# Layer 2 attention: the experts' four tiles at other places of the batch period, and layer 3's transposes, logits and powers behind the last values

### Which function is being tuned?

```python
    x = x + s * g                                   # end of layer 1; x is (8, 512, 128)
    xn = _layernorm(x, axis=-1)
    s = _L2_attn_ref(xn, L2_attn_Wq, L2_attn_Wk, L2_attn_Wv, L2_attn_Wo)
    g = _silu(_L2_ffn_ref(xn, L2_ffn_gate_w, L2_ffn_gate_b, L2_ffn_expert_w, L2_ffn_expert_b))
    x = x + s * g
    xn = _layernorm(x, axis=-1)                     # layer 3 begins
...
        scores = jnp.einsum('bhqd,bhkd->bhqk', q, k) / jnp.sqrt(jnp.float32(D))
        p = jax.nn.softmax(scores, axis=-1)
        o = jnp.einsum('bhqk,bhkd->bhqd', p, v)
        o = o.transpose(0, 2, 1, 3).reshape(B, S, D)
        return o @ Wo
...
        # _L2_ffn_ref: top 2 of 8 gates, dense experts
        logits = jnp.einsum('bsd,ed->bse', x, gate_w) + gate_b
...
        expert_out = jnp.einsum('bsd,edo->bseo', x, expert_w) + expert_b
        out = jnp.einsum('bseo,bse->bso', expert_out, gate_score)
...
        # _L3_attn_ref, a scan whose state matrix A (32x32) is applied by its powers A^1, A^2, A^4, ...
        def step(h, xt):
            h = h @ A.T + xt * Bv
            return (h, h @ Cv)
...
        # _L3_ffn_ref, the router
        logits = jnp.dot(x.astype(jnp.float32), router_w)
```

### Which lines change?

The four expert tiles move from offsets 21, 23, 27, 29 to 22, 28, 34, 38, the gates' transposes from -1 to 8, and what feeds and reads them (gate DMAs, GpSimd's gating, tanh) moves along; `wo` moves by one. In the tail the statistics of layer 3 come in every half step instead of every second, from h = 248; transposes and logits wait until h = 261, after the last values tile. The eight squarings leave the pipeline: they run after the last batch's logits, in bank 6, and ScalarE instead of VectorE copies them. GpSimd clears the pad tiles only when the last norm is written.

```diff
@@ -969,8 +969,8 @@
     TILES = HALF * 2
     NH, NTILE = HALF * NB, TILES * NB
     H0, H1 = -LEAD - 38, NH + LEAD + 20
-    OFF = {"xnT": -22, "q": -21, "qs": -19, "k": -17, "ks": -14, "lg": -12, "v": -6, "gT": -1, "m0": 9, "m1": 17,
-           "f0": 21, "f1": 23, "m2": 25, "f2": 27, "f3": 29, "m3": 33, "wo": LEAD + 50}
+    OFF = {"xnT": -22, "q": -21, "qs": -19, "k": -17, "ks": -14, "lg": -12, "v": -6, "gT": 8, "m0": 9, "m1": 17,
+           "f0": 22, "m2": 25, "f1": 28, "m3": 33, "f2": 34, "f3": 38, "wo": LEAD + 51}
     LATE = ("q", "qs", "k", "ks", "f0", "f1", "f2", "f3")
     place = {nb: i for i, (h, nb) in enumerate(sorted(
         (HALF * b + off, (n, b)) for n, off in OFF.items() for b in range(NB)))}
@@ -979,11 +979,13 @@
         b, rest = divmod(h + LEAD - off, HALF)
         return b if rest == 0 and 0 <= b < NB else None
 
-    TAIL, LATER = NH - LEAD + 1, NB - 1
-
-    def tail_at(h, off, n=LATER):
-        b, rest = divmod(h - TAIL - off, 2)
-        return b if rest == 0 and 0 <= b < n else None
+    TAIL, LATER, DONE = NH - LEAD + 9, NB - 1, NH + 5
+
+    def tail_at(h, off):
+        return h - TAIL - off if 0 <= h - TAIL - off < LATER else None
+
+    def done_at(h, off):
+        return h - DONE - off if 0 <= h - DONE - off < LATER else None
 
     def pair_at(h):
         return range(2 * h, 2 * h + 2) if 0 <= h < NH else range(0)
@@ -1125,23 +1127,13 @@
                         mm(misc[:, 0:D], gx[q][:, e * P:(e + 1) * P], M["l2_w"][:, e * D:(e + 1) * D],
                            start=(e == 0), stop=False)
                     mm(misc[:, 0:D], w8T[:, q * P:(q + 1) * P], M["l2_eb"][:], start=False).then_inc(made, 1)
-            if (b := tail_at(h, 3)) is not None:
+            if (b := done_at(h, 0)) is not None:
                 PE.wait_ge(mx_sem, TILES * NB)
                 turned3(b, bank[b % 2])
-            if (b := tail_at(h, 5)) is not None:
+            if (b := done_at(h, 2)) is not None:
                 logits3(b)
-            if (k := tail_at(h, 10, 8)) is not None:
-                PE.wait_ge(*misc_taken("m3", NB - 1))
-                PE.wait_ge(pwc6, k + 1)
-                for m in range(2):
-                    c = cur[:, k % 2, m]
-                    mm(misc[:, m * 256:m * 256 + P], c[:, 1, :], c[:, 0, :])
-                    last = mm(misc[:, m * 256 + P:m * 256 + 256], c[:, 0, :], c[:, 1, :])
-                last.then_inc(pw6, 1)
             if (b := misc_at(h, "wo")) is not None:
                 PE.wait_ge(ao_sem, b + 1)
-                if b == NB - 1:
-                    PE.wait_ge(pwc6, 9)
                 for q in range(NQ):
                     last = mm(misc[:, q * D:(q + 1) * D], wl["ao"][:, q * P:(q + 1) * P], M["l2_wo"][:])
                 last.then_inc(made, 1)
@@ -1194,7 +1186,7 @@
                     if q == 0:
                         A.wait_ge(a_sem, b)
                     A.copy(gt[:, q, :], misc[:, 0:D]).then_inc(taken, 1)
-            if (b := batch_at(h, 31)) is not None:
+            if (b := batch_at(h, 40)) is not None:
                 A.wait_ge(*misc_taken("f3", b))
                 if b >= 2:
                     A.wait_ge(x2_done, b - 1)
@@ -1247,7 +1239,7 @@
                     if name == "w" and b:
                         V.wait_ge(made, place["gT", b - 1] + 1)
                     route(name, wl, None, wl["w8"][:]).then_inc(*r2.one(name))
-            if (b := batch_at(h, 33)) is not None:
+            if (b := batch_at(h, 42)) is not None:
                 V.wait_ge(th_sem, b + 1)
                 stt(th[b % 2][:], th[b % 2][:], 1.0, gt[:], ALU.add, ALU.mult).then_inc(a_sem, 1)
             if (b := misc_at(h, "wo")) is not None:
@@ -1267,17 +1259,8 @@
                     V.wait_ge(*pool3.at("ks", NB - 1))
                     V.tensor_copy(XE[:, :, D + 1], rk("token")).then_inc(filled, 1)
                 normed3(b)
-            if (b := tail_at(h, 4)) is not None:
+            if (b := done_at(h, 1)) is not None:
                 xf3(b)
-            if h == TAIL + 9:
-                V.wait_ge(bd_load, 128)
-                V.wait_ge(*misc_taken("f3", NB - 1))
-                V.tensor_copy(pwT[0], cur[:, 0, :, 1, :]).then_inc(pwc6, 1)
-            if (k := tail_at(h, 11, 8)) is not None:
-                V.wait_ge(pw6, k + 1)
-                both = misc[:].rearrange("p (m c n) -> p m c n", m=2, c=2)
-                V.tensor_copy(pwT[k + 1], both[:, :, 1, :])
-                V.tensor_copy(cur[:, (k + 1) % 2], both).then_inc(pwc6, 1)
 
     SCALES = [(wt, n, e) for wt, n in zip(W3, ("l3_sv", "l3_s", "l3_s1")) for e in range(NE)]
     sc_load = [sem(f"scale_load{k}") for k in range(2)]
@@ -1292,12 +1275,12 @@
     def attention_pool():
         G.memset(QS[0][:].bitcast(F32), 0.0).then_inc(qs_zero, 1)
         for h in range(H0, H1):
-            if batch_at(h, 33) == NB - 1:
+            if batch_at(h, 40) == NB - 1:
                 G.wait_ge(made, place["f0", NB - 1] + 1)
                 G.memset(ST[:, 0:2, :], 0.0).then_inc(zero6, 1)
             if (b := tail_at(h, 1)) is not None:
                 rstd3(b)
-            for k in scales_at(h, (10, 13, 19)):
+            for k in scales_at(h, (10, 14, 23)):
                 wt, n, e = SCALES[k]
                 G.wait_ge(sc_load[k % 2], 32 * (k // 2 + 1))
                 G.tensor_tensor(wt[:, e, :], wt[:, e, :], scb[:, k % 2, :], ALU.mult).then_inc(sc_done, 1)
@@ -1339,7 +1322,7 @@
                 if b == 0:
                     G.memset(QS[1][:].bitcast(F32), 0.0).then_inc(qs_zero, 1)
             for q in range(NQ):
-                if (b := batch_at(h, (8, 11, 14, 17)[q])) is not None:
+                if (b := batch_at(h, (15, 18, 25, 32)[q])) is not None:
                     G.wait_ge(gx_load[q], 16 * (b + 1))
                     own = gx[q].rearrange("p (e t) -> p e t", e=NE)
                     G.tensor_tensor(own, own, XNT[:, b, q * P:(q + 1) * P].unsqueeze(1).to_broadcast([P, NE, P]), ALU.mult
@@ -1353,7 +1336,7 @@
 
     def attention_sp():
         for h in range(H0, H1):
-            if batch_at(h, 35) == NB - 1:
+            if batch_at(h, 42) == NB - 1:
                 S.wait_ge(zero6, 1)
                 for m in range(2):
                     for k in range(4):
@@ -1383,14 +1366,14 @@
                     S.wait_ge(*misc_taken(f"m{r}", b))
                     S.dma_start(QS[b % 2][24:P:32, r, :].bitcast(F32), nm[:, (4 * b + r) % 2, :].bitcast(F32)
                                 ).then_inc(qm_load, 16)
-            if (b := batch_at(h, 0)) is not None:
+            if (b := batch_at(h, 9)) is not None:
                 S.wait_ge(*misc_taken("gT", b))
                 if b >= 2:
                     S.wait_ge(gx_load[NQ - 1], 16 * (b - 1))
                 S.dma_start(gate_d[b % 2].rearrange("q e t -> e q t"), w8T[:].rearrange("e (q t) -> e q t", q=NQ)
                             ).then_inc(gate_out, 16)
             for q in range(NQ):
-                if (b := batch_at(h, (4, 6, 8, 11)[q])) is not None:
+                if (b := batch_at(h, (11, 13, 14, 16)[q])) is not None:
                     S.wait_ge(gate_out, 16 * (b + 1))
                     if b:
                         S.wait_ge(made, place[f"f{q}", b - 1] + 1)
@@ -1480,11 +1463,26 @@
     def norm3_pe():
         turned3(NB - 1, bank[(NB - 1) % 2])
         logits3(NB - 1)
-        PE.wait_ge(*r6.at("sel", 0))
-        mm(bank[5][:, 0:256], rk("below"), selm)
-        mm(bank[5][:, 256:512], rk("ones"), selm).then_inc(ranks6, 1)
+        for k in range(8):
+            PE.wait_ge(pwc6, k + 1)
+            for m in range(2):
+                c = cur[:, k % 2, m]
+                mm(bank[6][:, m * 256:m * 256 + P], c[:, 1, :], c[:, 0, :])
+                last = mm(bank[6][:, m * 256 + P:m * 256 + 256], c[:, 0, :], c[:, 1, :])
+            last.then_inc(pw6, 1)
+            if k == 1:
+                PE.wait_ge(*r6.at("sel", 0))
+                mm(bank[5][:, 0:256], rk("below"), selm)
+                mm(bank[5][:, 256:512], rk("ones"), selm).then_inc(ranks6, 1)
 
     def norm3_act():
+        A.wait_ge(bd_load, 128)
+        A.copy(pwT[0], cur[:, 0, :, 1, :]).then_inc(pwc6, 1)
+        for k in range(8):
+            A.wait_ge(pw6, k + 1)
+            both = bank[6][:].rearrange("p (m c n) -> p m c n", m=2, c=2)
+            A.copy(pwT[k + 1], both[:, :, 1, :])
+            A.copy(cur[:, (k + 1) % 2], both).then_inc(pwc6, 1)
         A.wait_ge(*r6.at("shift", 0))
         A.activation(ee, ee, ACT.Exp).then_inc(exp6, 1)
         A.activation(small[:, 6, :], small[:, 6, :], ACT.Exp).then_inc(exp6, 1)
@@ -1501,6 +1499,7 @@
 
     def norm3_pool():
         rstd3(NB - 1)
+        G.wait_ge(xn6, NB)
         for k in range(4):
             G.memset(lanes[k]["pad"][:], 0.0)
             last = G.memset(lanes[k]["cpad"][:], 0.0)
```

### What did one profiled run look like?

One profiled execution on the slowest core, in us unless ns is written; L12 is line 12 of the kernel. 1 busy time (PEld: TensorE's weight loads), 2 busy tenths in 40 slices (PEclk: granted clock), 3 DMA queues, 4 the chain that ended last, 5 costly groups with the idle time before them and its releaser, 6 DMA issues.

```text
span 1611.2 us, 22130 instructions
## 1 busy us (share of the span) xinstructions
PE 1195.8 (74%) x6178; PEld 651.3 (40%) x6178; DVE 932.6 (58%) x2524; ACT 723.9 (45%) x1886; POOL 498.3 (31%) x478
## 2 busy tenths in 40 slices
PE   5201999946945978888888888836679989888970
PEld 3100777743422423424424334422235545544550
DVE  5642777768356687877778776646433243534214
ACT  4442666651310476666566565402123453443434
POOL 1275344404024252343332531215721111211120
PEclk7555999976965798988889787765589999999995
DMA  9411122131013143233232330001110001100005
GB/s 330 143 54 50 55 59 58 54 111 50 3 32 106 21 113 107 38 104 91 56 99 55 98 106 17 3 16 38 51 36 25 23 26 27 29 24 25 22 23 157
DMA packets 74211, 102.14 MB, mean 63 GB/s; under 512 B 15368, under 2 KB 52912, under 8 KB 73648
## 3 DMA queue, kind: packets, MB, share of 16 engines
q1 hardware_dynamic: 63744, 80.14, 18.2%
q0 software_dynamic: 9344, 20.07, 3.8%
q10 hardware_dynamic: 1008, 0.51, 0.1%
HBM read 71.32 MB, written 30.29 MB: 63 GB/s over the span
## 4 chain that ended last, share of the span: by engine, by line
PE 49%; DVE 18%; POOL 10%; issue 10%; ACT 7%; DMA 5%; SPq 2%; POOLq 0%; ACTq 0%; DVEq 0%
PE bank L101 45%; DVE qmax L1215 5%; POOL x_scr L1799 4%; POOL x_scr L659 4%; PE bank L195 3%; DVE hT L634 2%; DVE ub L98 2%; ACT ST L530 1%; DMA yk<-y_scr 1%; POOL y_scr L664 1%; ACT hg L555 1%; SPq L1378 1%; DVE X L92 1%; DVE yk L98 1%; DVE XE L95 1%
## 5 line engine op out<-in xcount | busy, mean ns | idle before, releaser
L1215 DVE TENSOR_REDUCE qmax<-bank 128x1 f32<-128x512 f32 x512 | 328.8, 684 | 124.4 <-PE bank L101 119.7
L1161 ACT ACTIVATE ex<-bank 128x512 f32<-128x512 f32 x512 | 277.6, 594 | 204.5 <-PE bank L101 203.3
L101 PE MATMUL bank<-QS,KS 32*128 32x512 f32 x512 | 143.1, 550 | 60.7 <-DVE qmax L1215 54.4
L98 DVE SCALAR_TENSOR_TENSOR ub<-ST,decay,BXT 128x8 f32<-128x8 f32 x511 | 115.0, 225 | 97.6 <-ACT ST L530 79.1
L1804 POOL DMA_INDIRECT y_scr<-yb,di x72 | 70.1, 974 | 319.9 <-ACT yb L1761 315.2
L101 PE MATMUL bank<-KS,QS 24*128 24x512 f32 x512 | 153.9, 569 | 15.3 <-DVE qmax L1215 9.8
L530 ACT ACTIVATE ST<-ub 128x8 f32<-128x8 f32 x512 | 106.1, 207 | 125.5 <-DVE ub L98 105.6
L101 PE MATMUL bank<-ex,VA 128*32 128x512 f32 x1024 | 158.9, 697 | 0.0
L101 PEld LDWEIGHTS bank<-QS,KS 32*128 32x128 f32 x512 | 55.4, 202 | 200.2 <-ACT ex L1161 188.8
L92 DVE TENSOR_TENSOR vy<-ge,bank 128x512 f32<-128x512 f32 x72 | 49.5, 688 | 143.7 <-PE bank L101 125.7
L664 POOL DMA_INDIRECT y_scr<-yb,di x72 | 68.6, 953 | 112.5 <-ACT yb L561 110.1
(11 more groups left out here) (300 smaller groups left out, 2183.3 us busy)
## 6 DMA issues: line engine op xcount, KB each, us to landing
ST<-gate_d SPq DMA_DIRECT2D x32, 512.0 KB, 5.3
x_scr<-in_fill SPq DMA_DIRECT2D x2, 4680.0 KB, 18.6
xb<-x_scr SPq DMA_DIRECT2D x144, 65.0 KB
yk<-y_scr SPq DMA_DIRECT2D x16, 512.0 KB, 4.2
QS<-qhl SPq DMA_DIRECT2D x96, 64.0 KB
w<-in_l_w SPq DMA_DIRECT2D x16, 256.0 KB, 4.7
scb<-in_l_s SPq DMA_DIRECT2D x16, 256.0 KB, 6.1
y_scr<-yb,di POOLq DMA_INDIRECT x144
```

The lines of the kernel that those rows point to most:

```text
L98: return V.scalar_tensor_tensor(out=o, in0=x, scalar=s, in1=y, op0=op0, op1=op1)
L101: return PE.matmul(o, l, r, start=start, stop=stop)
L1161: A.activation(ex[:, n % 8, :], se_bank[n % 3][:], ACT.Exp, scale=SM_SCALE).then_inc(ex_sem, 1)
L1215: V.tensor_reduce(qmax[:, b % 2, r, 4 * g + q:4 * g + q + 1], sc_bank[j % 3][:], AX_X, ALU.max).then_inc(mx_sem, 1)
```

### How fast was the old version?

| | before |
|---|---|
| median of 3 runs | 1600.84 us (1590.73 to 1611.18) |
| profiled execution | 1612.52 us, span 1611.2 us |
| mean granted TensorE clock of the span | 0.821 |
| PE / DVE / ACT / POOL busy | 74% / 58% / 45% / 31% |
| DVE `qmax` reductions (L1215) | 512 of 684 ns, 328.8 us |
| ACT `ex` exponentials (L1161) | 512 of 594 ns, 277.6 us |

### Faster or slower?

The kernel now needs 3.5% more time.

The changed kernel takes 1659.34 us (median of 4 runs, 1658.89 to 1660.61) against 1600.11 us before (1590.73 to 1611.18, 4 runs). The ratio is 1.035, 95% interval 1.031 to 1.040: slower by about 57 us, where 1564 us was forecast. The profiled execution took 1658.89 us, with a span of 1657.6 us.

What follows compares the result with a forecast made beforehand. TensorE and VectorE were taken to limit each other through three score banks, the granted clock deciding which is slower. Savings of 28 + 10 - 4 + 3 = 37 us gave 1564 us, range 1535 to 1600.

Steps and rivals of the forecast that it cites:

- the change removes no matmul of the batches: In the batch periods: TensorE's batch matmuls stay the same in number; no cost was entered for the tiles' new places.
- tiles in the thin stretch would hold the clock up: Behind the clump of expert tiles, where the clock falls to 0.50: tiles at 34 and 38 prevent that, 28 us saved.
- The prediction's own rival: Thinner activity everywhere drops the clock several times a period, late squarings and logits lengthen the end: 1610 us; slower had chance 0.05.
- 10 - 4 + 3 = 9 us: Tail: 10 us from work leaving the loop, 4 us back for late transposes and logits, 3 us from the last norm.
- the forecast's 10: Tail before 1048.29: squarings, transposes and logits leave the loop, where pairs took 4.3 us against 2.6 us: about 10 us saved.
- not 4: Between last values and output projection: seven batches of transposes and logits need up to 21 us in 16 us, 4 us lost.
- The norm's piece: Last batch's norm, 4.12 us while GpSimd cleared pads, should take 1 us: 3 us saved.
- The squarings hide: In the tail: the squarings moved late run hidden behind sort and scatter, with no time entered in the sum.

### Why was the prediction wrong?

The forecast was 1564 us, 37 us saved. The measurement is 1659.34 us, ratio 1.035 (1.031 to 1.040), about 57 us lost.

**The main cause.** A batch runs through 32 half steps, and every second of them has a values group (eight matmuls, 1.06 us at clock 1.00) behind its score tiles, whose row maxima VectorE takes out of three banks. The expert tiles moved from odd offsets to even ones, that is from half steps without a values group into half steps with one. There TensorE issues no score tile for 3.4 us (873.23 to 876.65) while VectorE runs out of tiles to reduce, and the following half step has only score tiles and waits for VectorE. A pair of half steps with a tile went from 4.05 to 5.07 us at clock 1.00, with the same matmuls. Moving the four tiles one half step aside in the changed kernel (to 23, 29, 35, 37) brings 1659 down to 1604.95 us, ratio 0.999, which is 57 us by the ratios. Moving only two tiles of the kernel before onto values groups, still in their clump, costs 21.6 us, ratio 1.012 (1.005 to 1.019). Mean time between the starts of row maxima over batches 2 to 6, at the half steps with a tile and the one behind, worked out from the traces:

```
kernel                        half steps with a tile + the next, us              a period, us
before       21: 3.49+1.50   23: 2.56+1.59   27: 2.52+1.49   29: 2.70+1.47       64.2
changed      22: 4.81+1.67   28: 5.82+2.06    2: 5.35+1.41    6: 3.66+1.41       73.5
tiles aside  23: 1.93+1.74   29: 3.29+1.45    3: 2.89+4.10    5: 1.70+1.48       65.5
```

(34 and 38 are 2 and 6 of the next period, 35 and 37 are 3 and 5; in the last line some of a tile's time falls into the step before or behind, as at 22 with 4.17 us, and half step 4, with 4.10 us, also holds the output projection.) In the changed kernel the step behind a tile is short whatever came before: two reductions of 0.685 us, 1.37 us, are its floor. So what the long step loses can't be made up.

**The step that failed.** The prediction said that "the change removes no matmul of the batches" and took a moved tile for the same cost elsewhere: the price of the new place stands at nothing in its sum, and no reason is given. Then it looked only for what the new place would do to the clock. It read the clump in the trace without asking which half steps also hold a values group. The rows for it stood in TensorE's timeline of the kernel before: score tiles, values, score tiles, expert tile, by turns. What the runs showed in place of nothing is 1.0 us a tile and period at clock 1.00 and 11 to 14 us a tile over eight periods, with four tiles moved.

**The output projection.** It moved by one half step as well, from 67 to 68, onto a values group, and was priced at nothing too. The two half steps from its own on went from 3.93 to 4.80 us in every period of batches 2 to 6, some 7 us over eight periods by this row. No run puts it back by itself.

**The clock.** The prediction took 28 us from the thought that tiles in the thin stretch would hold the clock up. The clock was no better: over six periods it stood at 0.50 for 78.5 of 378.6 us before (21%) and for 122.9 of 435.9 us after (28%). In the changed kernel it went down to 0.50 near 835 us, right where TensorE had waited 2.44 us for the maxima. With the tiles aside it was 85.3 of 391.0 us (22%), so properly placed tiles don't raise it either: from first to last maximum that kernel needs 511.7 us, the kernel before 510.8 us. The term was worth nothing. The prediction's own rival was that the clock falls several times a period. In that period it fell at 835 and again near 859 us, but it had also fallen twice in a period of the kernel before, near 824 and 854 us. It isn't the main cause: with the tiles aside, and just as spread, the time is that of before. How much of the 57 us came through the longer time at the low clock wasn't isolated.

**The second cost.** GpSimd's gating slid onto the next batch's router, and a cast of VectorE took 2.26 us instead of 0.17 us in each of six periods. Putting the router ahead of GpSimd took the changed kernel from 1659 to 1641.70 us, ratio 1.021 after 1.035. Together with the tiles aside the same wait brought nothing more (1602.19 us, against 1604.95 us), since the cast then hides behind a tile. The two costs overlap; the second is one only in the kernel whose tiles stand on the values groups. The prediction had neither.

**The tail.** Here the direction was right and the terms too small: 10 - 4 + 3 = 9 us saved were forecast. With the new tail and every offset of the period as before the kernel took 1583.27 us, ratio 0.984 (0.978 to 0.990), 26 us. Between the last maximum and layer 3's first scatter the traces show 18.6 us of it: the time from the last maximum to the last exponential's start fell from 41.1 to 24.8 us (16 us for the forecast's 10), from there to the end of the output projection it rose from 22.1 to 23.0 us (the late transposes and logits gave back 0.8 us and not 4), and the norm of the last batch gave 3 us. In the whole change less of it shows: 80.4 us from last maximum to scatter, not 72.5. Two tiles of the last batch come behind the last maxima there. With the tiles moved aside they do as well, and it is 79.2 us, so the values groups hardly matter for this part. In the changed kernel's chain the values end at 1102.01 us. The output projection ends at 1121.80 us, 19.8 us later, where it was 18.2 us before (1051.19 to 1069.37): counted from the values' end, 1.6 us come back. It shares its piece with the last logits, which run on from the transposes. The norm's piece is 0.87 us in place of 4.12 us, as forecast. The squarings hide, as forecast: from the end of the last batch's logits to the first scatter it is 15.0 us in both (1082.25 to 1097.24 and 1131.44 to 1146.46).

**What stays open.** The change with its tiles aside is some 20 us slower than the new tail with the old period (ratios 0.999 and 0.984, and the intervals don't meet). The two profiled executions differ by 8 us only (1599.9 and 1591.8 us); the second is the slowest of its kernel's four runs. Of the 8 us, 7 lie between the last maximum and the first scatter (79.2 and 72.5 us), and they fit with the last batch's tiles coming later. The output projection, which stands on a values group in the first kernel and not in the second, is a candidate for some 7 us more. Neither was isolated.

### What carries over to other kernels?

In a software pipeline where two engines feed each other through few buffers, the time of a piece of work alone doesn't say what it costs. In this kernel the same tile cost its own 2.05 us in one half step and 1.0 us more in the next. Before moving a large piece, list for every step what each engine already does in it, its alternation between odd and even steps too, and put the piece where the feeding engine is idle, not behind the other large piece. Spreading the work over the period brought nothing here even on the light steps, and a loss on the others, and a gain expected from the clock should first be found in a stretch where the feeding engine isn't starved.

### What was not expected of the hardware?

- The clock didn't follow the spread of the work. At the same matmuls a period it stood at 0.50 for 21% of the time with the tiles in a clump, for 28% with them spread on values groups and for 22% spread beside them, in one profiled execution each. Spread beside them and with the router ahead of GpSimd it was 18%.
- A VectorE cast of 8 columns (0.17 us) and a subtraction of 32 columns (0.18 us) took 2.26 and 1.02 us while GpSimd multiplied a 128x1024 tile and a 128x512 tile. The small operation ended within 0.05 us of the large one. Taking this away gave 1.4% where TensorE had just starved VectorE for a tile, and nothing that can be measured where the cast lay under the tile.
